# Where the residual input x comes from in the x2 loop: another queue, another type, two slots instead of four

## What was changed

In the x2 loop of stage C the load of each x tile is issued by SyncE instead of GpSimd. It goes into a new f32 buffer, xf32c, of two slots, without a cast, where it went as bf16 into the four slots of xrot. The add that makes x2b reads the f32 tile. A load waits for the x2b of two tiles before instead of four. The store of x2b, which the diff does not touch, is already on SyncE and stands at the end of each turn of the loop.

```diff
--- before.py
+++ after.py
@@ -799,15 +799,16 @@
                     nc.sbuf_tensor(f"x2b{h}", [128, NDC * TH], BF16,
                                    side="right"))
 
+                xf32c = CS(nc.sbuf_tensor(f"xf32c{h}", [128, 2 * TH], F32))
                 v_x2 = {}; s_sq2 = {}; t_st2 = {}; y_sp = {}
                 for d in range(NDC if DBG_C_LEVEL >= 4 else 0):
-                    sl = d % 4
-                    w = dict(pgC) if d < 4 else {"s_v": v_x2[d - 4]}
-                    c = sch.emit("g", (lambda d=d, sl=sl: lambda g: g.dma_start(
-                        xrot[:, sl * TH:(sl + 1) * TH],
+                    sl = d % 2
+                    w = dict(pgC) if d < 2 else {"s_v": v_x2[d - 2]}
+                    c = sch.emit("y", (lambda d=d, sl=sl: lambda y: y.dma_start(
+                        xf32c[:, sl * TH:(sl + 1) * TH],
                         x_h[d * 128:(d + 1) * 128, t0:t0 + TH]))(),
-                        waits=w, inc=f"gx{sl}", inc_n=16)
-                    gx = c[f"gx{sl}"]
+                        waits=w, inc=f"yr{sl}", inc_n=16)
+                    gx = c[f"yr{sl}"]
 
                     def x2_fn(d=d, sl=sl):
                         def fn(v):
@@ -820,9 +821,9 @@
                             return v.tensor_add(
                                 x2b[:, d * TH:(d + 1) * TH],
                                 sqrot[:, (d % 2) * TH:(d % 2 + 1) * TH],
-                                xrot[:, sl * TH:(sl + 1) * TH])
+                                xf32c[:, sl * TH:(sl + 1) * TH])
                         return fn
-                    w = {f"gx{sl}": gx}
+                    w = {f"yr{sl}": gx}
                     c = sch.emit("v", x2_fn(), waits=w, n=3)
                     v_x2[d] = c["s_v"]
                     w = {"s_v": v_x2[d]}
```

## The program it belongs to

```python
# x: (8, 2048, 2048) f32; L0_attn_ref has inner width 4096, the FFN 6144
x = x + _layernorm(_L0_attn_ref(_layernorm(x), ...))
x = x + _layernorm(_L0_ffn_ref(_layernorm(x), ...))

# _L0_attn_ref
proj = hidden_states @ in_proj_w.T
gate = jax.nn.sigmoid(hidden_states @ gate_proj_w.T)
...                      # conv over 4 steps, silu, scan over the sequence
return combined @ out_proj_w.T

# _L0_ffn_ref, weights rounded to fp8
gate = jax.nn.silu(_quantized_matmul(x, gate_w, gate_scale))
up = _quantized_matmul(x, up_w, up_scale)
return _quantized_matmul(gate * up, down_w, down_scale)

# _layernorm
m = jnp.mean(x, axis=axis, keepdims=True)
v = jnp.var(x, axis=axis, keepdims=True)
return (x - m) / jnp.sqrt(v + eps)
```

## Baseline

| what | value |
|---|---|
| the two timed runs | 4661.57 and 5044.23 us |
| the profiled execution | 4658.32 us |
| its span, slowest core (7) | 4656.8 us |
| spans of the eight cores | 4620.8 to 4656.8 us |
| mean granted TensorE clock of core 7 | 0.885 |
| TensorE matmul busy | 3617.0 us (78%) |
| VectorE busy | 1430.5 us (31%) |
| ScalarE busy | 768.9 us (17%) |
| GpSimd busy | 259.7 us (6%) |

### Profiler output for the unedited kernel

One profiled execution on the slowest core, in us unless ns is written; L12 is line 12 of the kernel. 1 busy time (PEld: TensorE's weight loads), 2 busy tenths in 40 slices (PEclk: granted clock), 3 DMA queues, 4 the chain that ended last, 5 costly groups with the idle time before them and its releaser, 6 DMA issues. The chain is left out here.

```text
span 4656.8 us, 41945 instructions; the slowest of 8 cores (4620.8 to 4656.8 us)
## 1 busy us (share of the span) xinstructions
PE 3617.0 (78%) x16000; PEld 1583.4 (34%) x16000; DVE 1430.5 (31%) x1616; ACT 768.9 (17%) x700; POOL 259.7 (6%) x273
## 2 busy tenths in 40 slices
PE   1677876488499999899615877776967999999990
PEld 0233332133144444344302333332423444444440
DVE  3265655100621221100125565652043212110004
ACT  1133333000200000001111333331020000000100
POOL 1111110010000000000011111100110000000000
PEclk7788888798699999999857888887978999999995
DMA  6999996999422222233257545535753222213324
GB/s 119 90 91 89 93 88 56 75 95 93 84 39 39 38 38 39 28 34 41 43 133 104 55 47 54 50 37 55 73 90 44 38 39 39 39 21 41 41 30 106
DMA packets 1023973, 285.01 MB, mean 61 GB/s; under 512 B 996816, under 2 KB 996864, under 8 KB 1021472
## 3 DMA queue, kind: packets, MB, share of 16 engines
q0 software_dynamic: 414240, 164.86, 37.5%
q1 hardware_dynamic: 609536, 117.46, 15.1%
HBM read 488.86 MB, written 62.91 MB: 118 GB/s over the span
## 5 line engine op out<-in xcount | busy, mean ns | idle before, releaser
L451 PE MATMUL pp<-ln,inslab 128*128 128x512 bf16 x2048 | 519.2, 418 | 341.5 <-ACT Xb L135 202.8
L451 PE MATMUL pp<-ln2b,g 128*128 128x512 bf16 x3072 | 682.4, 380 | 82.0 <-DVE g L135 82.0
L1034 PE MATMUL pp<-fuse,d 128*128 128x512 bf16 x3072 | 672.7, 381 | 26.2 <-DVE d L135 26.2
L451 PE MATMUL pp<-ln2b,u 128*128 128x512 bf16 x3072 | 678.7, 379 | 0.0
L698 PE MATMUL pp<-comb,ost 128*128 128x512 bf16 x2048 | 467.5, 391 | 170.0 <-DMA ost<-wout 170.0
L451 PEld LDWEIGHTS pp<-ln2b,g 128*128 128x128 fp8e4 x3072 | 301.3, 98 | 448.6 <-issue 88.7
L451 PE MATMUL pp<-ln,gslab 128*128 128x512 bf16 x2048 | 452.5, 379 | 0.1
L135 DVE TENSOR_SCALAR utmp<-pp,usc_s 128x1024 bf16<-128x1024 f32 x96 | 123.3, 1284 | 1020.4 <-PE pp L451 1020.4
L1034 PEld LDWEIGHTS pp<-fuse,d 128*128 128x128 fp8e4 x3072 | 301.6, 98 | 392.8 <-issue 33.6
L451 PEld LDWEIGHTS pp<-ln,inslab 128*128 128x128 bf16 x2048 | 213.6, 105 | 648.2 <-issue 452.9
L451 PEld LDWEIGHTS pp<-ln2b,u 128*128 128x128 fp8e4 x3072 | 300.6, 98 | 362.5
(11 more groups left out here) (93 smaller groups left out, 1844.7 us busy)
## 6 DMA issues: line engine op xcount, KB each, us to landing
inslab<-win POOLq DMA_DIRECT2D x64, 512.0 KB, 7.9
gslab<-wgt POOLq DMA_DIRECT2D x64, 512.0 KB, 10.9
ost<-wout POOLq DMA_DIRECT2D x32, 1024.0 KB, 12.8
g<-wg8s SPq DMA_DIRECT2D x96, 256.0 KB, 3.3
u<-wu8s SPq DMA_DIRECT2D x96, 256.0 KB, 3.3
d<-wd8s SPq DMA_DIRECT2D x32, 768.0 KB, 7.0
xf<-x SPq DMA_DIRECT2D x32, 512.0 KB, 5.0
xrot_p<-x POOLq DMA_DIRECT2D x64, 256.0 KB, 6.5
```

What stands on the lines that cost most here:

```text
L451: last = t.matmul(pp[pair][:, sub * 512:(sub + 1) * 512], slab[:, slot * nk * 128 + k * 128: slot * nk * 128 + (k + 1) * 128], mov[:, k * ...
L1034: last = t.matmul(pp[d % 2][:, sub * 512:(sub + 1) * 512], d8[:, sl * FI + k * 128: sl * FI + (k + 1) * 128], fuse[:, k * TH + sub * 512: ...
```

## On the chip

The kernel now needs 3.3% more time.

The changed kernel takes 4851.74 us (median of 11 runs) against 4722.75 us for the kernel before (median of 10 runs). The ratio is 1.0328 with a 95% interval of 1.0262 to 1.0394: 3.3% slower.

What follows compares the result with a forecast made beforehand. VectorE led the x2 loop; after the change each load would wait for the previous tile's store, 8.1 us a tile instead of 2.53. About 84 us a half, 168 in both, on 4658 gave 4825 us, 8 in 10 between 4770 and 4885.

Steps and rivals of the forecast that it cites:

- From 4658 us: Whole kernel: the base time to which the loss in the two x2 loops was added, giving 4825 us.
- its 168 us: x2 loops of both halves: fifteen tiles add 84 us and the first 0.5, about 84 us a half.
- A tile after the change, predicted 8.1 us: x2 loop: two issues 0.7, a landing 4.5 and arithmetic 2.9 make 8.1 us a tile instead of 2.53.
- The claim that the number of slots does not matter while the store stands ahead of the load: SyncE's queue: load d+1 cannot be issued until tile d is finished, whatever the two slots allow.
- The add that reads the f32 tile, forecast at 1.23 instead of 0.69 us: x2 loop, VectorE: an operation reading the f32 loads takes 1.23 instead of 0.69 us.
- Nothing given back, nothing won back: Freeing GpSimd of casting loads gives nothing back; nothing later wins the loss back, as TensorE idles through the loop.
- The way to not slower: a load that lands in 2.0 us: x2 loop: 5.6 us a tile, both halves add 92 us, kernel ends at 4750 us; within 2% given 0.05.

## Looking back

### Why the prediction was right in its mechanism and wrong in its base

**The main cause.** The changed kernel is 3.3% slower because the load of x tile d+1 stands behind the store of x2b tile d in SyncE's list, and that store waits for tile d to be finished. Each load's full latency is then waited out, fifteen times in each half: VectorE sat idle for 5.0 us a tile in the first half and 5.7 in the second, 161.4 us in all. With this order alone undone, and queue, type and two slots kept, the two x2 loops fell from 246 to 129 us and the ratio to the kernel before from 1.033 to 1.014; with four slots as well, the loops took 88 us. With this order imposed on the kernel before, by issuing its x2b stores from the queue of its loads, its loops went from 77 to 259 us and the kernel from 4652 to 4830 us.

**Where the wait stands.** The Trainium skill, "DMA: Bandwidth & Descriptors", in its section "Anatomy of one DMA — SWDGE (gpsimd) path", says that any semaphore wait of a DMA happens on the sequencer that issues it, before dispatch. The trace agrees: after the change each of the 30 loads inside the loops left 0.41 to 0.83 us after the start of the store's issue, and never before it. The Trainium skill, on the same page, section "Issuing engines are not separate DMA queues", says that using several issuing engines saves only issue time. For the transfers that may hold; here the choice of list cost most of the 169 us by the waits that stand in it.

**The step that failed: "From 4658 us".** The prediction added its 168 us to one profiled execution and came to 4825 us. The median of the two timed runs before, which it also had, was 4852.9 us, so as a time 4825 lies under the stated time of the kernel before, while the text forecast a slowdown. Ten runs put the time before at a median of 4722.75 us, between 4659.76 and 5183.56, and the kernel after at 4851.74. The base was thus 65 us below the median before, and the forecast time came out 26.7 us under the one measured, inside its range of 4770 to 4885 only because the medians differ by 129 us and not by 168. That it fell inside is luck. One good execution of a kernel whose runs spread this widely is a basis for a difference and not for a time. As a difference, 168 us compares with 162.7 between the two profiles and with the 153 us (122 to 184) that the ratio gives on 4658 us.

**A tile after the change, predicted 8.1 us.** Measured on the slowest core 7.83 in the first half and 8.59 in the second, and averaged over the eight cores 7.90 and 8.09. The sum had 0.7 for the issue of a store and a load, 4.5 from a load's issue to its landing and 2.9 for arithmetic; one turn of the first half, from the end of an add to the end of the next, showed 0.49, 4.39 and 2.83. The issue of the load was counted twice, since the landing already runs from the issue: 0.2 to 0.3 us too much. For the second half of that core the landing was too short: the loads landed in 5.2 us at the median there against 4.2 in the first. The two misses cancelled: the loops grew by 79.5 and 89.9 us, 169.4 in all, against a forecast of 84 each, 168. That agreement is partly luck.

**The claim that the number of slots does not matter while the store stands ahead of the load.** Right. The changed kernel with four slots instead of two and nothing else took 8.22 and 8.53 us a tile.

**The add that reads the f32 tile, forecast at 1.23 instead of 0.69 us.** Right: 1225 against 692 ns, 16 us in both loops. The Trainium skill, "VectorE: DVE Perf Modes", section "The perf-mode tier table", gives a tensor_tensor two speeds, one twice the other, the fast one with bf16 in SBUF and the slow one with f32. The trace has the two speeds, a factor of 1.77 apart here, and shows that one f32 operand of two is enough for the slow one.

**Nothing given back, nothing won back.** Taking the casting loads off GpSimd brought nothing that can be seen. The time outside the loops shrank by 6.7 us between the two profiles. The changed kernel with four slots has the same code outside its loops and differs there from the changed kernel by 9.4 us (4582.6 against 4573.2), so 6.7 us says nothing. The reason given, that TensorE does little during the loop and idles through it, overstates it: TensorE was busy for 24.5 of the 39 us of the first loop before the change, and for 28.0 of 118 us after it. It had 60 matmuls in each, and what grew was its idle time, so the loss could not be won back there.

**The way to not slower: a load that lands in 2.0 us.** The fastest of the changed kernel's loads of x in the loop's buffer landed in 3.6 us, so this way was not open.

### What to carry to other kernels

In a list that runs in order, what a DMA waits for includes everything ahead of it, so before moving a load to another queue, write out that queue's list in order and look for an entry that waits for the consumer of the load before. If one is there, more slots do nothing; put the next loads ahead of it. Moving the store to a third list should do the same, which was not tried. A wait for a load can also stand at the one operation that reads it: here two operations of 0.69 us that do not read x stood behind it in every tile, and moving the wait to the add was not tried either. And take the base of a forecast from the timed runs and only the difference from the profile.

### What the runs showed that was not expected

**Early loads delay TensorE's first output matmul, and the kernel with two of them loses time in each half.** The loads that wait only for stage B go out at the start of stage C, together with the first tiles of the output weights, wout. TensorE waits for those tiles twice. The timelines of the kernel before and then of the kernel after show the output matmuls behind the two waits, with the waits in brackets:

```profile
869.05 30.46 PE L698 MATMUL pp<-comb,ost 128*128 128x512 bf16 x128 [73.58 <-DMA ost<-wout]
...
910.52 16.40 PE L698 MATMUL pp<-comb,ost 128*128 128x512 bf16 x64 [10.14 <-DMA ost<-wout]
```

```profile
878.36 29.81 PE L698 MATMUL pp<-comb,ost 128*128 128x512 bf16 x128 [78.32 <-DMA ost<-wout]
...
913.84 15.33 PE L698 MATMUL pp<-comb,ost 128*128 128x512 bf16 x64 [4.80 <-DMA ost<-wout]
```

The first wait grew from 73.58 to 78.32 us with one early load. It was 78.35 us with four slots and the order kept, where again one load goes out early; 82.49 with the loads ahead and two slots, 86.47 with four, and 74.33 with the loads on GpSimd, behind wout in its list. The wait differs from core to core (64 to 74 us in the kernel before), but its mean over the eight cores goes the same way: 70.1 us before, 73.6 with one early load, 78.5 with two, 82.3 with four.

The first wait is not the cost, since the second one shrinks. From the end of stage B to the first x2b add, averaged over the cores, the kernel before took 388.2 us, the kernel after 387.2 and the kernel with two loads ahead 392.7. From the last x2b add of the first half to the first of the second they took 2210.2, 2208.5 and 2215.4 us. So one early load cost nothing that shows, and with two the stretches ahead of the loops are 4.5 and 5.2 us longer. With the 50.6 us more in its loops, on the same average, these 9.7 us account for the 60.2 us by which the mean span of that kernel's cores is longer. That the early loads and nothing else cause the 9.7 us was not isolated. Holding these loads back until the output matmuls run was not tried.

**A casting load alone is about as fast as a plain one.** In the kernel before, with up to four out, the casting loads of the x2 loop took 6.9 us (first half) and 6.6 us (second) to land at the median. One at a time, with the store on GpSimd's queue, they took 4.4 and 5.2 us; the changed kernel's f32 loads took 4.2 and 5.2. What a load in flight costs alone cannot be read from its median with others beside it.

**The second half looks slower, but only on some cores.** On the slowest core of each profile a tile took 8.59 us in the second half against 7.83 in the first after the change, 8.53 against 8.22 with four slots and the order kept, and 8.93 against 8.31 with the store on GpSimd. Over the eight cores the two halves average 118.5 and 121.4, 121.2 and 121.2, and 124.2 and 125.8 us. After the change cores 0 to 3 took 5 to 11 us longer in the second loop, and cores 4 to 7 between 5 us less and 1 us more. Why the loads of one core land later than those of another stays open.

**TensorE's clock fell with the longer loops, and it cost little.** The mean granted clock from the first to the last x2b add is 0.50, the 1.2 GHz level, after the change; before, it was 0.63 and 0.60 over the same stretches. The 3072 gate matmuls after them took 683.9 us instead of 682.4.
